# Attention on one Trainium2 core: the value products of two steps issued together at every odd step

## The edit

At an odd step the value products of two steps are issued one after the other, those of three steps ago and those of two steps ago; at an even step none are issued. The value products of an even step thus come one step later than before. The order of the other products of a step is written as a table, with the same content for even and odd steps, and is as it was. The semaphore count that the first value products of a run wait for is noted when the run begins.

```diff
--- before.py
+++ after.py
@@ -61,6 +61,7 @@
 VROW = VSTEP * (HEADS - 1) + 32
 PROB_SETS = 4
 BURST_LAG = 2
+SCORES_AHEAD = (((), (), (0, 1, 2), (3,)), ((), (), (0, 1, 2), (3,)))
 EVAC_PV_AT = QUAD * BURST_LAG - 1
 RMS_EPS = float(np.finfo(np.float32).eps)
 LN_EPS = 1e-5
@@ -926,6 +927,7 @@
 
 
             tbank_turns = [0]
+            turns_ahead = {}
 
             def tbank():
 
@@ -958,7 +960,7 @@
                 if kt == 0 and n == 0:
                     pe.wait_ge(v_back[b % 2], 16 * (b // 2) + 16)
                 if kt == 0:
-                    pe.wait_ge(S.tbank_free, tbank_turns[0])
+                    pe.wait_ge(S.tbank_free, turns_ahead[N])
                 pe.wait_ge(S.p_ready, QUAD * step + QUAD)
                 for g in range(QUAD):
                     lo = VSTEP * (QUAD * (n // 2) + g)
@@ -1028,22 +1030,22 @@
                 N, kt = step // NT, step % NT
                 b, n = N // HALVES, N % HALVES
                 unit, pair = QUAD * step, 16 + LEAD + 2 * step
-                if step >= BURST_LAG:
+                scores = [(pair + i // 2, i % 2) for i in range(4)] if pair < 16 * HALVES * B else []
+                if kt == 0:
+                    turns_ahead[N] = tbank_turns[0]
+                if kt % 2 == 1 and step > BURST_LAG:
+                    pv_burst(step - BURST_LAG - 1)
                     pv_burst(step - BURST_LAG)
-                weight_matmul(unit)
-                weight_matmul(unit + 1)
-                if kt == SHIFT_AT and N < B * HALVES - 1:
-                    shift_transpose(N + 1)
-                if b >= 1:
-                    after_attention(b - 1, n, kt)
-                if pair < 16 * HALVES * B:
-                    score_matmul(pair, 0)
-                    score_matmul(pair, 1)
-                    score_matmul(pair + 1, 0)
-                weight_matmul(unit + 2)
-                if pair < 16 * HALVES * B:
-                    score_matmul(pair + 1, 1)
-                weight_matmul(unit + 3)
+                for u, scores_ahead in enumerate(SCORES_AHEAD[kt % 2]):
+                    if u == 2:
+                        if kt == SHIFT_AT and N < B * HALVES - 1:
+                            shift_transpose(N + 1)
+                        if b >= 1:
+                            after_attention(b - 1, n, kt)
+                    for i in scores_ahead:
+                        if scores:
+                            score_matmul(*scores[i])
+                    weight_matmul(unit + u)
                 if kt == TURN_AT and N > 0:
                     pv_transpose(N - 1)
             for step in range(NT * HALVES * B - BURST_LAG, NT * HALVES * B):
```

## What the kernel has to compute

```python
def _L1_attn_ref(x, ln_g, ln_b, w_qkv, b_qkv, w_rel, w_out, b_out):
...
    qkv = (xn @ w_qkv + b_qkv).reshape(b, t, 3, H, hd)      # b 4, t 1024, H 16, hd 8
    qkv = jnp.transpose(qkv, (2, 0, 3, 1, 4))
    q, k, v = (qkv[0], qkv[1], qkv[2])
    scores = jnp.einsum('bhqd,bhkd->bhqk', q, k) * scale
    rel_pe = _relative_sinusoidal(t, hd, scores.dtype)
    rel_bias = rel_pe @ w_rel
    idx = jnp.arange(t)[:, None] - jnp.arange(t)[None, :] + (t - 1)
    bias = jnp.transpose(rel_bias[idx], (2, 0, 1))[None]
    attn = jax.nn.softmax(scores + bias, axis=-1)
    out = jnp.einsum('bhqk,bhkd->bhqd', attn, v)
    out = jnp.transpose(out, (0, 2, 1, 3)).reshape(b, t, dim)
    return out @ w_out + b_out
```

## Where the time went without the edit

| what | value |
|---|---|
| median of three runs | 1549.96 us (1547.79 to 1562.82) |
| profiled execution, its own time | 1546.7 us |
| span of the profile | 1545.0 us |
| TensorE busy | 1414.4 us, 92% |
| TensorE weight loads busy | 633.2 us, 41% |
| VectorE busy | 1074.9 us, 70% |
| ScalarE busy | 862.6 us, 56% |
| from 800 to 1300 us: TensorE, VectorE, ScalarE busy | over 99%, about 84%, about 74% |
| granted TensorE clock there | 1.00 |

### Its profile

One profiled execution on the slowest core, in us unless ns is written; L12 is line 12 of the kernel. 1 busy time (PEld: TensorE's weight loads), 2 busy tenths in 40 slices (PEclk: granted clock), 3 DMA queues, 4 the chain that ended last, 5 costly groups with the idle time before them and its releaser, 6 DMA issues. The chain is left out here.

```text
span 1545.0 us, 21289 instructions
## 1 busy us (share of the span) xinstructions
PE 1414.4 (92%) x7543; PEld 633.2 (41%) x7543; DVE 1074.9 (70%) x2056; ACT 862.6 (56%) x1751; POOL 275.5 (18%) x409
## 2 busy tenths in 40 slices
PE   6998998899889988999999999999999999985886
PEld 3655564565557553222223232233322333322353
DVE  7756567648755577888887879888888888843023
ACT  6555235425431322677777777777777767773142
POOL 2211121112111203000000110501104111043452
PEclk9979899899979998999999999999999999998898
DMA  4070000200010922111101111011101100000135
GB/s 123 12 194 14 1 1 14 100 1 1 29 73 1 164 101 100 36 22 22 22 2 22 39 22 22 27 24 40 22 15 25 26 2 2 1 5 26 42 100 172
DMA packets 47344, 64.45 MB, mean 42 GB/s; under 512 B 9731, under 2 KB 34894, under 8 KB 45399
## 3 DMA queue, kind: packets, MB, share of 16 engines
q1 hardware_dynamic: 44166, 58.84, 14.7%
q0 software_dynamic: 3072, 4.25, 0.8%
HBM read 33.08 MB, written 32.03 MB: 42 GB/s over the span
## 5 line engine op out<-in xcount | busy, mean ns | idle before, releaser
L591 PE MATMUL ps<-space 128*32 128x512 f32 (+5 forms) x4608 | 846.9, 477 | 33.9 <-DVE space L1901 14.6
L2046 DVE TENSOR_REDUCE smax<-ps 128x1 f32<-128x1024 f32 x512 | 605.2, 1220 | 117.7 <-PE ps L591 111.6
L1417 ACT ACTIVATE space<-ps 128x512 f32<-128x512 f32 x1024 | 555.3, 595 | 210.9 <-PE ps L591 210.3
L591 PEld LDWEIGHTS ps<-space 128*32 128x32 f32 (+5 forms) x4608 | 248.8, 110 | 603.4 <-ACT space L1417 328.6
L1510 POOL TENSOR_SCALAR eps_sum<-mv 128x4 f32<-128x4 f32 x32 | 7.3, 229 | 615.1 <-DVEq L1766 614.6
L1272 ACT ACTIVATE btok<-ps 128x128 f32<-128x128 f32 x32 | 8.9, 277 | 147.7 <-issue 80.1
L591 PE MATMUL ps<-ones,ident 128*128 128x512 bf16 x271 | 71.3, 415 | 15.9 <-POOLq L1613 12.3
L591 PE MATMUL ps<-w_exp,space 128*128 128x128 f32 x512 | 79.0, 304 | 0.0
L591 PEld LDWEIGHTS ps<-w_exp,space 128*128 128x128 f32 x512 | 67.6, 207 | 15.3 <-issue 15.2
L1860 DVE SCALAR_TENSOR_TENSOR space<-space,conv_w 128x512 f32<-128x512 f32 x96 | 71.2, 750 | 2.3
L1609 POOL DMA_INDIRECT expert_in<-space,slot x64 | 62.9, 983 | 36.2 <-issue 19.3
(11 more groups left out here) (252 smaller groups left out, 1487.7 us busy)
## 6 DMA issues: line engine op xcount, KB each, us to landing
q_rows<-space SPq DMA_DIRECT2D x24, 256.0 KB, 2.4
k_rows<-space SPq DMA_DIRECT2D x24, 256.0 KB, 2.9
space<-k_rows SPq DMA_DIRECT2D x16, 384.0 KB, 5.2
space<-q_rows SPq DMA_DIRECT2D x16, 384.0 KB, 6.8
expert_out<-x_all SPq DMA_DIRECT2D x2, 2048.0 KB, 19.2
space<-expert_out SPq DMA_DIRECT2D x4, 1024.0 KB, 9.0
v_rows<-space SPq DMA_DIRECT2D x4, 668.0 KB, 3.7
space<-v_rows SPq DMA_DIRECT2D x4, 668.0 KB, 6.5
```

The source lines that it names most:

```text
L591: return nc.tensor.matmul(out, lhsT, rhs, start=first, stop=last)
L1417: nc.scalar.activation(prob[:, QUAD * (step % PROB_SETS) + unit % QUAD, :], bank(STB + unit % 2), ACT.Exp)\
L2046: v.tensor_reduce(smax[:, N % 2, i:i + 1], ps[:, b0:b0 + 2, :].rearrange("p k n -> p (k n)"), AX.X, ALU.max).then_inc(S.s_max, 1)
```

## A guess before measuring

It took attention's step chain through TensorE and ScalarE, VectorE close behind, as the bound. 128 pairs losing 0.42 us each add 54 us, overlap with transposes and shifts takes a little off: 1600 us, range 1570 to 1628.

## Timing with the edit

Change in run time: +4.6%.

| | before | after |
|---|---|---|
| median of 10 runs each | 1552.14 us | 1625.19 us (1618.55 to 1629.78) |
| ratio after / before | | 1.0455, 95% interval 1.0424 to 1.0486 |
| profiled execution, its own time | 1546.7 us | 1616.24 us |
| span of the profile | 1545.0 us | 1614.5 us |
| first to last exponential of attention, from their starts in the trace | 777.7 us | 846.9 us |

The changed kernel is slower by 4.6%. In the two profiled executions all of it lies in attention: 846.9 - 777.7 = 69.2 us, and the spans differ by 69.5 us.

What follows compares the result with a forecast made beforehand.

Steps and rivals of the forecast that it cites:

- The direction, slower by over 1%: Whole kernel: the time after the change is more than 1% above the one before, chance 0.86.
- Three waits in a row: Even step: first two weight products wait for exponentials (about 2.12, 2.65 us), then third score for the second maximum (3.44 us).
- Two joined bursts take 1.85 to 2.00 us: TensorE in attention: two value bursts together take 1.85 to 2.00 us, as the second may save its fill and load.
- The size of the loss in a pair: Attention: value products start at about 4.34 us, a pair takes 6.2 to 6.3 against 5.78 us; 0.42 us each counted.
- Transposes and shifts would take a little off: Attention: overlap with transposes and shifts that already wait takes a little off the 54 us added.
- The strongest way to the other side, 19 us saved by joining: Attention: products do not wait as chained, joining saves 0.15 us a pair, 1531 us; faster by over 1% had chance 0.06.

## Looking back

### Why the prediction was right, and where its size was off

**The main cause.** A plain pair is an odd step and the even one behind it, with no transposes in them. Value products need nothing that is new, so a burst of them (1.00 us of TensorE) between two steps is where ScalarE and VectorE catch up. The change takes it away between the odd and the even step. The even step's first two weight products then wait for the odd step's last two exponentials (loads at 2.16 and 2.65 us after the odd step's first), and its third score product waits for the odd step's second maximum (3.49 us). So the joined value products start at 4.47 us where the second burst of the kernel before starts at 2.89 + 1.89 = 4.78 us: dropping 1.00 us of work brought the end of the even step forward by 0.31 us only. The added second burst costs 0.86 us behind it. The sum, 0.55 us, is what a plain pair lost (5.77 to 6.32 us from first exponential to first exponential); over 128 pairs attention grew by 69.2 us, 0.54 us each, of which about 5.5 us in all stand with four stretches of a lower TensorE clock. With the second burst put back between the steps, behind the odd step's last weight product, and every burst a step later than at first, the kernel took 1555.87 us and a plain step 2.89 us again.

**The direction, slower by over 1%: right.** The time was 4.6% above the one before. At 1625 us it lies inside the range of 1570 to 1628 us, but close to its upper end and 25 us above the 1600 us that was forecast.

**Three waits in a row: right, and close.** The even step's first two weight products were said to load at about 2.12 and 2.65 us and did at 2.16 and 2.65; the third score product was said to be released at 3.44 us and was loaded at 3.49. That the waits stand behind one another was shown: with each maximum over half of its keys the kernel took 1602.33 us, with exponentials of half of the queries (383 instead of 596 ns, value products as long as before) 1608.77 us, and with both 1554.65 us. With either one shortened alone, the other still holds the even step.

**Two joined bursts take 1.85 to 2.00 us: right, at the low end.** They took 1.85 us, so the second one costs 0.86 us.

**The size of the loss in a pair: too small.** The prediction put the value products at 4.34 us and then took 0.42 us a pair, the low end of its own 6.2 to 6.3 us, for 54 us and 1600 us; a plain pair lost 0.55 us, and the median was 1625 us. The term that was too small is the way from the end of the maximum to the value loads, counted as 0.90 us (four strides of about 0.22 us) and measured as 1.03 us: the third score product loads 0.05 us after that end, and the value loads come 0.98 us later. The last stride is longer than the others, since the value products follow a weight product by 0.32 us, as the trace of before already had it (914.45 to 914.77). These 0.13 us a pair are 17 of the missing 25 us. The other term is TensorE's granted clock, which the prediction left out: about 5.5 us stand with the four stretches of 3.4 us at 0.50 in the profile after. And the median lies 9 us above the profiled execution (1616.24 us). Of twelve executions of the changed kernel, the four with a mean clock of 0.949 to 0.955 took 1616 to 1620 us, the profiled one among them, and the six with 0.941 to 0.945 took 1625 to 1630 us; executions of the kernel before had 0.948 to 0.956. Only the profiled one has a trace, so where the others ran at the lower clock is not shown.

**Transposes and shifts would take a little off: they did, but the lower clock put as much back.** The transpose of a shift stands in an even step, ahead of the score products, so it fills part of the wait for the maximum (0.24 us instead of 0.51 is left), and a pair with one lost 0.41 us (medians 5.99 to 6.40). A pair with the transposes of a finished run, which stand at the end of an even step, lost the full 0.55 (6.21 to 6.76 us). Thirteen pairs that end one run and begin the next lost 0.80 to 0.86 us, for reasons that stay open, and the four with the lower clock 1.45 to 2.04. Without these four the average pair lost 0.50 us, which is 6 us less over 128 pairs than 0.55 each, where the prediction took off 4; with them it lost 0.54 us.

**The strongest way to the other side, 19 us saved by joining: there is such a saving, but it was paid for several times over.** The prediction worked it out as 0.15 us a pair. The second burst costs 0.86 instead of 1.00 us, 0.14 less, and value products are entered once instead of twice, about 0.12 us more by the strides. Seen as a whole it was 0.14 us: with exponentials and maxima both halved, and the even step's score products put between its weight products, a plain pair took 5.54 us against 5.68 in the kernel before with both halved. The Trainium skill, TensorEngine Tiling (Array Packing), Key Properties, says that a change of tiling mode drains the engine; the longer strides into and out of value products (about 0.32 us instead of 0.22 into them, and 1.00 us for a burst, where the second of two joined ones costs 0.86) agree with that, though no run parts a drain from other costs of a change.

### What to carry to other kernels

When two or three engines take turns in a tight loop, look at what the main engine does while the others catch up: work without fresh inputs is worth most between the stretches that hand over results, and gathering it into fewer, longer blocks takes that slack away. Before moving such a block, write the next loads' times as a chain of "latest of" terms (the exponential, the maximum, the stride) and count entry and exit strides as the trace has them; removing one gate alone shows little when another stands right behind it. The Trainium skill, Perfetto Trace Analysis, Optimization Strategy, says that the same gap repeating on the engine that should be saturated can mean too little SBUF or PSUM for the next tile; the 0.50, 0.39 and 0.51 us gaps of every plain pair of the changed kernel fit that, with two banks for weight products and two pairs for scores, though more banks were not tried here.

### What the runs showed that was not expected

- Shorter exponentials do not shorten the turn of a two-bank pipeline in proportion. With 383 ns instead of 596 ns the even step's first weight product moved only from 2.16 to 1.95 us after the odd step's first, because 0.43 us from load to the start of the exponential stay.
- Shortening either engine's work alone in the changed kernel gave 23 and 16 us, both together 71 us, as medians against 1625.19 us (13.8, 15.3 and 61.2 us of attention in the traces).
- A new gate can lower the total in the view of waits: loads waiting for ScalarE fell from 159.1 to 109.1 us in a stretch of 400 us while the kernel became slower.
- With the same work and a different order, TensorE's granted clock fell to 0.50 in four stretches of 3.4 us within attention, where the kernel before held 1.00 throughout. With the second burst put back between the steps it held 1.00 again.
